# NF4 dequantisation sums on 32x32 tiles of the TensorE array instead of 64x64

**Trace summary.** How to read it: one execution, slowest core, us unless ns; L and a number is a source line. 1 busy time by engine, 2 the same in 40 slices (tenths; PEclk the granted TensorE clock), 3 DMA queues, 4 the chain that set the end, 5 groups by cost and what they waited for, 6 DMA issues and landing times. The chain is left out here.

```text
span 540.1 us, 11219 instructions; the slowest of 8 cores (531.1 to 540.1 us)
## 1 busy us (share of the span) xinstructions
PE 443.9 (82%) x4604; PEld 222.3 (41%) x4604; DVE 400.3 (74%) x709; ACT 281.1 (52%) x361; POOL 162.7 (30%) x197
## 2 busy tenths in 40 slices
PE   3598988878278999999999999974457878489996
PEld 2253333323143444444544444533234544235453
DVE  6679886796788988888988751736597785579755
ACT  3225565545267887779887741314475467034111
POOL 3501334484205322233322010138726600330000
PEclk9989597879888999999999999968567799689999
DMA  8931100013003011111002011109335225000000
GB/s 233 284 93 67 56 2 2 4 7 81 1 1 73 9 41 43 41 41 30 14 2 61 1 59 29 30 12 309 96 94 171 82 80 158 0 1 2 1 19 20
DMA packets 29139, 31.70 MB, mean 59 GB/s; under 512 B 12576, under 2 KB 18336, under 8 KB 29088
## 3 DMA queue, kind: packets, MB, share of 16 engines
q1 hardware_dynamic: 28080, 30.30, 19.8%
q10 hardware_dynamic: 1008, 0.69, 0.5%
HBM read 26.63 MB, written 0.52 MB: 50 GB/s over the span
## 5 line engine op out<-in xcount | busy, mean ns | idle before, releaser
L1164 ACT ACTIVATE nf_sign<-nf_vn,nf_offset 128x1536 f16<-128x1536 f32 x70 | 107.0, 1570 | 2.8 <-PEq L507 2.0
L665 DVE TENSOR_REDUCE a_Mx<-score 128x2 f32<-128x256 f32 (+2 forms) x96 | 80.0, 862 | 22.8 <-PE score L814 22.4
L639 ACT ACTIVATE a_PT<-score 128x1024 f32<-128x1024 f32 (+2 forms) x80 | 64.4, 810 | 57.9 <-PE score L842 38.1
L1154 DVE TENSOR_SCALAR nf_over<-nf_vn 128x1536 f16<-128x1536 f32 x80 | 83.1, 1039 | 0.0
L842 PE MATMUL score<-a_Qst,a_Kst 50*128 50x128 f16 (+5 forms) x256 | 32.9, 301 | 20.1 <-DVE a_Mx L665 12.1
L828 PE MATMUL score<-a_Kst,a_Qst 48*128 48x128 f16 (+2 forms) x192 | 34.0, 361 | 16.6 <-DMA a_Qst<-a_qs 13.1
L1187 PE MATMUL score<-nf_sign,nf_diag 64*64 64x512 f16 x480 | 45.1, 389 | 0.8 <-ACT nf_sign L1164 0.8
L1267 POOL TENSOR_TENSOR f_hT_lo<-f_xn,f_hT_hi 128x512 f16<-128x512 f32 x11 | 12.9, 1169 | 104.9 <-ACT f_hT_hi L1534 104.9
L1187 PE MATMUL score<-nf_over,nf_diag 64*64 64x512 f16 x320 | 31.7, 387 | 14.9 <-DVE nf_dq L1303 11.4
L552 POOL TENSOR_SCALAR_AFFINE_SELECT a_PT<-a_PT 128x256 f32<-128x256 f32 x64 | 28.9, 469 | 43.7 <-ACT a_PT L639 43.3
L858 PE MATMUL turn<-a_PT,a_V 128*32 128x128 f32 (+5 forms) x512 | 40.5, 427 | 1.3 <-DVE a_msp L675 1.3
(11 more groups left out here) (227 smaller groups left out, 1056.3 us busy)
## 6 DMA issues: line engine op xcount, KB each, us to landing
nf_raw<-in_w SPq DMA_DIRECT2D x22, 256.0 KB, 4.2
dq_unit<-in_w SPq DMA_DIRECT2D x5, 1024.0 KB, 10.9
nf_w<-in_w SPq DMA_DIRECT2D x4, 704.0 KB, 13.8
w_raw<-in_wqkv SPq DMA_DIRECT2D x4, 512.0 KB, 8.8
xres<-in_w SPq DMA_DIRECT2D x2, 1024.0 KB, 5.7
ao<-in_w SPq DMA_DIRECT2D x2, 1024.0 KB, 5.5
nf_vn<-in_wqkv SPq DMA_DIRECT2D x4, 384.0 KB, 3.7
a_Qst<-a_qs SPq DMA_DIRECT2D x21, 64.0 KB, 2.5
```

Of the source, the lines that this page charges most:

```text
L639: act.activation(PT[hh][:, :, chunk_at[c]:chunk_at[c] + chunk_n[c]], score[pair_of["T", s, hh, c]][:, :, 0:chunk_n[c]], ACT.Exp, scale=sca ...
L665: dve.tensor_reduce(Mx[:, u, :, e, qt], score[pair_of["S", g, hh, t]][:, :, s_at[qt]:s_at[qt] + KEYS * (qt + 1)], AX.X, ALU.max).then_inc( ...
L1154: dve.tensor_scalar(over[place % len(over)], unit.vn[i % 2][:, :], NF4_BOUNDS[k], first, ALU.is_le if k < ZERO else ALU.is_gt, ALU.mult).t ...
L1164: act.activation(signs[made % len(signs)], unit.vn[i % 2][:, :], ACT.Sign, scale=SIGN_LINES[n][0], bias=self.offset[:, n:n + 1]).then_inc( ...
```

**Timings so far.**

| what | value |
|---|---|
| median of 3 runs | 540.54 us (540.29 to 541.82) |
| the profiled execution, its own time | 542.06 us |
| its span on the slowest core (core 4) | 540.1 us |
| TensorE matmul busy | 443.9 us, 82% |
| VectorE busy | 400.3 us, 74% |
| ScalarE busy | 281.1 us, 52% |
| GpSimd busy | 162.7 us, 30% |
| SyncE, one `nf_am12o<-nf_am` transfer, median in its tile view | 596 ns, x44 |
| SyncE, `nf_am3o<-nf_am` transfers | x8, 115.71 to about 122.1 us |

**Task.**

```python
def nf4_quant_dequant(w):                     # blocks of 64 weights
    flat = w.reshape(-1, 64)
    absmax = max(abs(flat), axis=1)
    normalized = flat / where(absmax == 0, 1.0, absmax)
    idx = searchsorted((NF4_CODE[:-1] + NF4_CODE[1:]) * 0.5, normalized)
    return (NF4_CODE[idx] * absmax).reshape(w.shape)
gate = x @ dq(w1).T      # w1, w2: (1376, 512)
up   = x @ dq(w2).T
y    = (silu(gate) * up) @ dq(w3).T           # w3: (512, 1376)
```

**Change tried.** Each part of a sum is now sixteen matmuls of 32x32 tiles, 384 columns wide, into four PSUM banks (row group r into bank r), in place of four 64x64 ones of 512 columns and four of 256. A partition's 1536 columns are now four segments of 384, each with 256 columns of w1 or w2 and 128 of w3. The rows of the three matrices are loaded in groups of 32 partitions to suit, the maxima are written to their places in sixteen transfers of 32x32 blocks (before: four for each unit of w1 and w2, and eight for w3), and the scaling is one instruction for each bank (before: one for w1 and w2 and one, a mask later, for w3). The maxima of w1 and w2 are first copied so that each stands for 32 columns. The float values summed are the same.

```diff
 class W3Absmax:
     def load(self, sp):
-        for a in range(4):
-            sp.dma_start(self.w3all[:, a, :], w3.rearrange("(t p r) h -> t r p h", p=P, r=2)[a // 2][a % 2]).then_inc(self.s_load[a], 16)
+        rows = w3.rearrange("(r x q y) h -> x r q y h", r=TILES, x=2, y=2)
+        for x in range(2):
+            for r in range(TILES):
+                sp.dma_start(self.w3all[TILE * r:TILE * (r + 1), 2 * x:2 * x + 2, :], rows[x][r]).then_inc(self.s_load[x], 16)
...
-    def place(self, sp):
+    def place(self, sp, am_out):
         sp.wait_ge(self.s_step, self.STEPS)
-        for i in range(2):
-            for t in range(2):
-                for r in range(2):
-                    sp.dma_start(self.am3o[64 * t:64 * t + 64, :, i, r, :],
-                                 self.am3[64 * i:64 * i + 64, 2 * t + r, :].rearrange("p (u g) -> p u g", g=P // G32)).then_inc(self.s_o, 16)
+        for r in range(TILES):
+            for c in range(TILES):
+                sp.dma_start(am_out[TILE * c:TILE * (c + 1), :, r, N12:], self.am3[TILE * r:TILE * (r + 1), c, :].rearrange(
+                    "p (u g) -> p u g", g=P // G32)).then_inc(self.s_o, 16)
 class W12Rows:
     def load(self, sp, i):
-        for a in range(2):
-            sp.dma_start(self.raw[n][64 * a:64 * a + 64, :].rearrange("p (j d) -> p j d", j=2),
-                         w12.rearrange("a (t j p) d -> a t p j d", j=2, p=64)[a][i]).then_inc(self.s_ld[n], 16)
+        rows = w12.rearrange("a (t c q) (e d) -> t a e q c d", c=TILES, q=TILE, e=2)
+        for r in range(TILES):
+            sp.dma_start(self.raw[n][TILE * r:TILE * (r + 1), :].rearrange("p (c d) -> p c d", c=TILES),
+                         rows[i][r // 2][r % 2]).then_inc(self.s_ld[n], 16)
     def prepare(self, dve, i):
...
+        link(dve.tensor_copy(am32[:, :, :].rearrange("p c (b two) -> p (c b) two", two=2), am[:, :].unsqueeze(2).to_broadcast([P, 2 * D // BS, 2])), False)
...
     def place(self, sp, i):
-        sp.wait_ge(self.s_c, self.LEN * i + 1)
-        wait(sp, self.s_dq12, i - 1)
-        wait(sp, self.s_q, self.LEN_Q * (i - 1))
-        for a in range(2):
-            for j in range(2):
-                sp.dma_start(self.am12o[i % 2][64 * j:64 * j + 64, a, :], self.am[64 * a:64 * a + 64, j, :]).then_inc(self.s_am, 16)
+        sp.wait_ge(self.s_c, self.LEN * i + 2)
+        for r in range(TILES):
+            for c in range(TILES):
+                sp.dma_start(self.am_out[TILE * c:TILE * (c + 1), i, r, 0:N12], self.am32[TILE * r:TILE * (r + 1), c, :]).then_inc(self.s_am, 16)
 class CodeSteps:
     def accumulate(self, pe, unit, i, at, over, signs):
...
-            for a, j in ((0, 0), (1, 1), (0, 1), (1, 0)):
-                half = slice(64 * a, 64 * a + 64)
-                prod = pe.matmul(bank[a][64 * j:64 * j + 64, :], self.diag[half, first + part, :], mask[half, j * D:(j + 1) * D], **ends)
-            if ends["stop"]:
-                prod.then_inc(unit.s_acc12, 1)
-            for a, j in ((0, 0), (1, 1), (0, 1), (1, 0)):
-                half = slice(64 * a, 64 * a + 64)
-                prod = pe.matmul(bank[2 + a][64 * j:64 * j + 64, 0:D // 2], self.diag[half, first + part, :],
-                                 mask[half, 2 * D + j * D // 2:2 * D + (j + 1) * D // 2], **ends)
+            for k in range(TILES):
+                for r in range(TILES):
+                    c = (r + k) % TILES
+                    rows = slice(TILE * r, TILE * (r + 1))
+                    prod = pe.matmul(bank[r][TILE * c:TILE * (c + 1), 0:SEG], self.diag[rows, first + part, :],
+                                     mask[rows, c * SEG:(c + 1) * SEG], **ends)
 ffn0, VectorE
-        def scaled12(i):
...
-        def scaled3(i):
...
+        def scaled(i):
+            if i == 0:
+                dve.wait_ge(w12_in.s_used, w12_in.masks(0)[0])
+                dve.wait_ge(w3_in.s_o, N_AM)
+            else:
+                dve.wait_ge(w12_in.s_used_sign, w12_in.masks(i)[1])
+            dve.wait_ge(w12_in.s_am, N_AM * (i + 1))
+            wait(dve, s_tp12, 2 * i)
+            wait(dve, s_tp3, i)
+            for r in range(TILES):
+                dve.scalar_tensor_tensor(out=dq[:, r, :].rearrange("p (g c) -> p g c", c=G32),
+                                         in0=bank[r][:, 0:SEG].rearrange("p (g c) -> p g c", c=G32), scalar=SIGN_SUM if i else 0.0,
+                                         in1=am_out[:, i, r, :].unsqueeze(2).to_broadcast([P, SEG // G32, G32]),
+                                         op0=ALU.add, op1=ALU.mult).then_inc(s_dq, 1)
...
             mask(0)
             if old:
-                scaled12(i - 1)
+                scaled(i - 1)
             mask(1)
-            if old:
-                scaled3(i - 1)
             mask(2)
 ffn0, TensorE
-                                        pe.wait_ge(s_dq12, i)
-                                        pe.wait_ge(s_dq3, i)
+                                        pe.wait_ge(s_dq, TILES * i)
```

More of the change, by code:

```diff
@@ L963, in program @@
         NGR = H0P // G32
+        TILE = 32
+        TILES = P // TILE
+        SEG = 3 * D // TILES
+        N12 = 2 * D // TILES // G32
+        N_AM = 16 * TILES * TILES
         class W3Absmax:
@@ L970, in __init__ @@
             def __init__(self, ctx):
-                self.w3all = sb(ctx, "nf_w3", [P, 4, H0P])
+                self.w3all = sb(ctx, "nf_w3", [P, TILES, H0P])
                 self.g32 = sb(ctx, "nf_g32", [P, 2, 2 * (H0 // G32)])
                 self.am3, self.ra3 = sb(ctx, "nf_am3", [P, 4, NGR]), sb(ctx, "nf_ra3", [P, 4, NGR])
-                self.am3o = sb(ctx, "nf_am3o", [P, HT0, 2, 2, P // G32])
                 self.blk = sb(ctx, "nf_blk", [P, 2, H0 // G32])
-                self.s_load, self.s_step, self.s_o = [sem(f"nf_l3_{a}") for a in range(4)], sem("nf_pre"), sem("nf_am3_o")
+                self.s_load, self.s_step, self.s_o = [sem(f"nf_l3_{x}") for x in range(2)], sem("nf_pre"), sem("nf_am3_o")
             def load(self, sp):
-                for a in range(4):
-                    sp.dma_start(self.w3all[:, a, :], w3.rearrange("(t p r) h -> t r p h", p=P, r=2)[a // 2][a % 2]).then_inc(self.s_load[a], 16)
+                rows = w3.rearrange("(r x q y) h -> x r q y h", r=TILES, x=2, y=2)
+                for x in range(2):
+                    for r in range(TILES):
+                        sp.dma_start(self.w3all[TILE * r:TILE * (r + 1), 2 * x:2 * x + 2, :], rows[x][r]).then_inc(self.s_load[x], 16)
             def absmax(self, dve, a):
@@ L985, in absmax @@
                     dve.memset(self.am3[:, :, :], 1.0).then_inc(self.s_step, 1)
-                dve.wait_ge(self.s_load[a], 16)
+                dve.wait_ge(self.s_load[a // 2], 16 * TILES)
                 n = H0 // G32
@@ L1004, in inverse @@
                 link(dve.reciprocal(ra3[:, :, :], ra3[:, :, :]))
[L1006 removed]
+            def place(self, sp, am_out):
                 sp.wait_ge(self.s_step, self.STEPS)
[L1010 to L1014 removed]
+                for r in range(TILES):
+                    for c in range(TILES):
+                        sp.dma_start(am_out[TILE * c:TILE * (c + 1), :, r, N12:], self.am3[TILE * r:TILE * (r + 1), c, :].rearrange(
+                            "p (u g) -> p u g", g=P // G32)).then_inc(self.s_o, 16)
         class W12Rows:
[L1020 removed]
+            LEN, LEN_Q = 4, 6
             UNIT = 3 * D
@@ L1025, in __init__ @@
                 self.s_ld = [sem(f"nf_ld{i}") for i in range(n)]
-                self.am, self.ra12 = sb(ctx, "nf_am12", [P, 2, D // BS]), [sb(ctx, f"nf_ra12_{i}", [P, 2 * D // BS]) for i in range(2)]
-                self.am12o = [sb(ctx, f"nf_am12o_{i}", [P, 2, D // BS]) for i in range(2)]
+                self.am, self.am32 = sb(ctx, "nf_am12", [P, 2 * D // BS]), sb(ctx, "nf_am12_32", [P, TILES, N12])
+                self.ra12 = [sb(ctx, f"nf_ra12_{i}", [P, 2 * D // BS]) for i in range(2)]
+                self.am_out = sb(ctx, "nf_am_out", [P, HT0, TILES, N12 + P // G32])
                 self.sq = sb(ctx, "nf_sq", [P, 2 * D // BS])
@@ L1031, in __init__, with parts @@
                 self.vn = [sb(ctx, f"nf_vn{i}", [P, 3 * D]) for i in range(2)]
-                self.s_c, self.s_am, self.s_q, self.s_vn, self.s_over, self.s_sign, self.s_used, self.s_used_sign, self.s_acc12, self.s_dq12 = [
-                    sem(f"nf_{k}") for k in ("c", "am_o", "q", "vn", "over", "sign", "used", "used_sign", "acc12", "dq12")]
+                self.s_c, self.s_am, self.s_q, self.s_vn, self.s_over, self.s_sign, self.s_used, self.s_used_sign, self.s_dq = [
+                    sem(f"nf_{k}") for k in ("c", "am_o", "q", "vn", "over", "sign", "used", "used_sign", "dq")]
             def load(self, sp, i):
                 n = i % len(self.raw)
-                for a in range(2):
-                    sp.dma_start(self.raw[n][64 * a:64 * a + 64, :].rearrange("p (j d) -> p j d", j=2),
```

(91 more changed lines are left out.)

8 lines of the change are left out of this document (removed).

**After the run.** Run time went up by 0.64%.

The changed kernel took 545.45 us (543.53 to 547.02, 12 runs) against 542.12 us of the kernel before in the same sessions; the ratio is 1.0064, with a 95% interval of 1.0044 to 1.0084. It is slower, where faster was forecast. In some executions, whatever the kernel, cores of one die or of both are granted a lower TensorE clock and the time is some per cent longer; so it was in all seven executions of the kernel before that stand beside the first three experiments, and in three of five of the first experiment.

A forecast was written before the change was run, and what follows sets the result against it. VectorE was to replace TensorE as the bound; 14 us from ten units, about 1 from unit 0's sums and 1 from earlier scalings, less about 1 for longer SyncE lists, made 15 us: 525.5 us, range 514 to 548.

The forecast's parts named there:

- A part of the sums: First feed-forward network, TensorE: sixteen small tiles take 0.16 to 0.24 us, likeliest 0.20, against 0.32; saves about 2.4 us a unit.
- The other side that was named: TensorE: 32x32 pairs no faster than 27 ns, a part 0.43 us, kernel about 563 us; slower overall had 0.24.
- VectorE becomes the bound: First feed-forward network: VectorE sets the pace at 15.0 us a unit, 15.4 with small waits; ten units save 14 us.
- The four scalings: VectorE, each unit: four scalings of 384 columns take 2.2 us against 1.9 before.
- SyncE issues sixteen transfers a unit: First feed-forward network: sixteen transfers at 0.6 us take 9.5 us, about 12 with four loads, fitting under 15.
- Longer lists in attention: Attention: SyncE's longer lists give back about 1 us of the saving.
- unit 0's sums and the earlier scaling: Unit 0's sums within attention save perhaps 1 us; scalings before the second mask start unit 1's sums about 1 us earlier.
- The sum: Whole kernel: all savings less the give-back come to 15 us, giving 525.5 us; faster had chance 0.70.

The follow-up runs named there:

- the first three experiments: Changed kernel with two buffers for copied maxima, 535.4 us; kernel before with sixteen w1/w2 maxima transfers a unit, 590.34 us; that with every SyncE list lengthened, 598.28 us.
- the first experiment: Changed kernel with the copy of the maxima alternating between two buffers, all sixteen transfers kept: 535.4 us, against 549.35 us of the kernel before.

**Why the prediction was wrong.**

**The main cause.** The faster sums were worth about 13 us, and a wait that the change made long took all of it back and more. The maxima of a unit now leave one buffer by sixteen small transfers in place of four. SyncE issues one in 0.6 us, so they take 10.4 us instead of 2.4, and VectorE may not find the next unit's maxima until the last has landed. With sixteen such transfers in the old kernel (and a destination for every unit) it took 553.19 us against 542.75, ratio 1.0207; with a second source buffer beside that, 542.04 us, ratio 0.9984. The changed kernel with a second buffer took 535.4 us, where the kernel before took 549.35 on that chip; that pair has no interval, as cores of both ran at a lower clock, but on the cores granted 0.89 of the clock or more the median span was 522.3 against 536.4 us.

Point by point:

- *A part of the sums takes 0.16 to 0.24 us, likeliest 0.20.* Right: 0.17 us. The other side that was named, that the small tiles go no faster than 27 ns each and a part takes 0.43 us, did not come: their starts are 10.6 ns apart. The Trainium skill ("TensorEngine Tiling (Array Packing)", section Instruction Overhead) gives each matmul an overhead of about 60 cycles. An estimate from that figure, sixteen in a row at 2.4 GHz, would be 0.40 us a part; the trace disagrees for tiles that run side by side, 0.17 us for sixteen. "TensorE: Matmul & The Clock Gate" of the Trainium skill, section Measured speedup vs the span model, counts about 4 ns of issue for each packed tile; an estimate from that figure is 0.06 us for sixteen, and the trace, with 0.17 us, does not show that pace for parts in a row either.
- *VectorE becomes the bound, at 15.0 us a unit, 15.4 with small waits, in place of 16.8; ten units save 14 us.* Right in kind, and the saving came out near for a reason that is partly luck. With the reduction's waits gone, VectorE is busy 19.71 of 20 us and a steady unit takes 14.8 us. But a steady unit took 16.2 us before, not 16.8: that was the average over ten steps, the first of them 21.6 to 23.1 us long. Both ends of the forecast were 0.6 us too long, and the 1.4 us between them came true. The four scalings were sized at 2.2 us and take 1.94, about as much as the two before them (1.22 and 0.68). From the first to the last unit's scaling the median core needs 155.1 us in place of 167.9, 12.8 us less; of the first two steps, the first shrank to 19.0 us and the second grew from 16.5 to 17 or 18.
- *SyncE issues sixteen transfers a unit in 9.5 us, with the loads about 12, and that fits under 15 us.* This is the step that failed. The length was somewhat short (the lists took 10.4 us in the first turn and 11.0 to 12.0 in the next ones, with the loads 12.4 to 15.0 us) and, above all, it was compared with the wrong thing. The list had to fit between two reductions on VectorE, which wait for its last transfer, and not into a whole unit. In the first turn of the loop two units are prepared one behind the other; where nothing holds them up their reductions start 4.3 to 4.4 us apart. There the changed kernel's VectorE stood 9.34 us and TensorE 11.33 us on the slowest core; in the next turn VectorE stood 5.0 us. In the feed-forward network such waits came to 13.5 us in the median core.
- *Longer lists in attention give back about 1 us, unit 0's sums and the earlier scaling save 2.* Missed. The same wait stands within attention too: where the second unit's maxima are found, 1.8 to 2.4 us on seven of the changed kernel's eight cores. The first feed-forward network started at 140.8 us in the median core, before at 136.8. In the kernels with the old tiles, sixteen transfers and one source buffer it started at 139.4 to 140.2 us, in the two kernels with two source buffers (old tiles and new) at 134.7 and 135.6. On the one core of the changed kernel that showed no such wait it started at 137.0. So the buffer costs here 4 to 5 us, more than the wait itself: TensorE stands 3.0 to 3.6 us behind it in place of 1.1 to 1.2, and from 76 to 92 us its granted clock is then 0.68 to 0.69, where two source buffers have 1.00 on seven of eight cores. The old kernel is mixed here without any such wait, 1.00 on four cores and 0.79 on four, so its median start of 136.8 us is itself partly a matter of the clock.
- *The sum.* A gain of 12.8 us stood against 13 us of waits in the feed-forward network (168.1 against 167.9 us there), and the start of that network was 4 us later. The result was 3.3 us slower; I had named 525.5 us and a range from 514 to 548 us, which holds the time but not the direction.

**What to carry to other kernels.**

Where a change turns few transfers into many, multiply the issue time by their number and then ask who waits for the last one: the writer of their source buffer, and whether the program ever prepares two units in a row. Look for the shortest distance between two writers of that buffer in the trace, not for the average length of a unit; an average over the units can also hide a long first one (16.8 us here, where a steady unit took 16.2). A wait that makes TensorE stand can cost more than its length, as the 2 us in attention did. A second buffer of 128 bytes a partition made the difference between 0.6% slower and about 2.5% faster (535.4 against 549.35 us).

**What the runs showed of the hardware.**

- Sixteen matmuls of 32x32 tiles and 384 columns, with their sixteen weight loads, pass in 0.17 us at full clock (granted 1.00 from 260 to 264 us): 10.6 ns a pair, against 40 ns a pair for the eight larger ones (0.32 us). I had bounded the issue of weight loads at 10 ns each; load and matmul together keep that pace.
- A transfer costs SyncE 0.59 us in the median whether it moves 32 partitions by 8 values or 64 partitions by 8 (591 and 596 ns). The Trainium skill ("DMA: Bandwidth & Descriptors", section Rules for kernel authors) advises one 128-partition transfer instead of two on disjoint halves. The traces agree as to the issue time: four transfers took 2.4 us, sixteen of the same data 10.4.
- Behind a stand of TensorE of 3.0 to 3.8 us in attention, the granted clock from 76 to 92 us was 0.68 to 0.69 on all fifteen cores of two profiled kernels with that stand; with a stand of 1.1 to 1.2 us it was 1.00 on most cores and 0.79 on the others. Behind the stand of 11.33 us on the slowest core of the changed kernel, it was 0.74 from 160 to 180 us; the cores of the kernel before have 0.91 or 1.00 there.
- Four scalings of 384 columns take 547 ns each in the tile view and 1.94 us together, so neighbours overlap by about 0.08 us; a sum of single durations (2.19 us) overstates them.
